# The end of a transformer layer in another order: gate products, gates and bias additions earlier, LoRA products later

**Profile.** How to read it: one execution, slowest core, us unless ns; L and a number is a source line. 1 busy time by engine, 2 the same in 40 slices (tenths; PEclk the granted TensorE clock), 3 DMA queues, 4 the chain that set the end, 5 groups by cost and what they waited for, 6 DMA issues and landing times.

```text
span 698.7 us, 11006 instructions
## 1 busy us (share of the span) xinstructions
PE 681.5 (98%) x3488; PEld 573.1 (82%) x3488; DVE 474.0 (68%) x1132; ACT 440.3 (63%) x1217; POOL 465.4 (67%) x453
## 2 busy tenths in 40 slices
PE   7999999899999999999999999999999999989987
PEld 6888888788888888888888888888888888877865
DVE  5587777677666667676767676666667676787651
ACT  3475587677666777666767676676777777653210
POOL 6486668395767767676758585858596958466600
PEclk8999999999999999999999999999999999999999
DMA  8468844413131312131213122120223130100012
GB/s 277 141 244 331 293 171 169 177 35 103 34 95 31 95 31 95 31 95 30 95 35 104 48 81 70 56 92 33 99 58 109 46 110 1 32 0 1 1 46 76
DMA packets 44025, 64.11 MB, mean 92 GB/s; under 512 B 3648, under 2 KB 24384, under 8 KB 43968
## 3 DMA queue, kind: packets, MB, share of 16 engines
q1 hardware_dynamic: 43968, 63.41, 27.6%
HBM read 43.47 MB, written 19.92 MB: 91 GB/s over the span
## 4 chain that ended last, share of the span: by engine, by line
PE 92%; DVE 2%; ACT 2%; POOL 1%; issue 1%; DMA 1%; SPq 0%; POOLq 0%; ACTq 0%
PE ob L427 9%; PE ob L428 9%; PE ob L429 9%; PE pj L429 9%; PE pj L427 9%; PE pj L428 8%; PE pv L427 5%; PE pv L429 5%; PE pv L428 5%; PE tl L517 4%; PE sc L428 3%; PE sc L427 3%; PE sc L429 3%; PE sc L502 2%; PE tu L429 1%; PE tu L427 1%
## 5 line engine op out<-in xcount | busy, mean ns | idle before, releaser
L733 ACT ACTIVATE probs<-probs,row_min 128x128 f32<-128x128 f32 x256 | 101.0, 395 | 81.3 <-DVE row_min L1092 81.3
L1050 DVE TENSOR_TENSOR pj<-pj,cos_sb 128x512 f32<-128x512 f32 x64 | 44.8, 700 | 125.6 <-ACT rope_sin L663 125.6
L883 POOL TENSOR_TENSOR rope_sin<-rope_sin,sin_sb 128x512 f32<-128x512 f32 x64 | 83.0, 1298 | 59.0 <-ACT rope_sin L663 58.9
L663 ACT ACTIVATE rope_sin<-pj 64x512 f32<-64x512 f32 x128 | 75.8, 592 | 69.7 <-PE pj L429 68.8
L898 POOL TENSOR_TENSOR pT<-pT,band_sb 128x512 fp32r<-128x512 f32 x48 | 62.1, 1294 | 82.4 <-ACT pT L663 75.7
L427 PE MATMUL pj<-xT_hi,wq_hi 128*128 128x512 f32 x256 | 104.1, 406 | 0.0
L429 PE MATMUL pj<-xT_hi,wq_lo 128*128 128x512 f32 x256 | 100.3, 392 | 0.0
L428 PE MATMUL pj<-xT_lo,wq_hi 128*128 128x512 f32 x256 | 99.9, 390 | 0.0
L427 PE MATMUL ob<-wo_hi,oT 128*128 128x512 f32 x192 | 76.0, 396 | 0.0
L428 PE MATMUL ob<-wo_lo,oT 128*128 128x512 f32 x192 | 75.4, 393 | 0.0
L429 PE MATMUL ob<-wo_hi,oT 128*128 128x512 f32 x192 | 74.7, 389 | 0.0
(11 more groups left out here) (245 smaller groups left out, 1900.9 us busy)
## 6 DMA issues: line engine op xcount, KB each, us to landing
keys<-oT SPq DMA_DIRECT2D x16, 512.0 KB, 2.7
raw<-in_wq SPq DMA_DIRECT2D x32, 256.0 KB, 2.8
k_sb<-keys SPq DMA_DIRECT2D x16, 512.0 KB, 3.5
v_sb<-values SPq DMA_DIRECT2D x32, 256.0 KB, 4.2
raw<-in_wo SPq DMA_DIRECT2D x32, 256.0 KB, 2.6
values<-pT SPq DMA_DIRECT2D x10, 512.0 KB, 4.2
values<-stage SPq DMA_DIRECT2D x6, 512.0 KB, 5.1
resid<-in_x SPq DMA_DIRECT2D x8, 256.0 KB, 5.6
```

The lines of the kernel that those rows point to most:

```text
L663: return nc.scalar.activation(dst, src, ACT.Copy)
L733: last = nc.scalar.activation(e, e, ACT.Exp, bias=row_min[:, s % SMALL, i:i + 1], scale=-1.0, accum_out=row_sum[:, s % SMALL, i:i + 1])
L883: nc.gpsimd.tensor_tensor(rope_sin[:, :], rope_sin[:, :], sin_sb[:, :], ALU.mult).then_inc(q_scaled, 1)
L1050: TT(pj_bank[s % 2][:, :], pj_bank[s % 2][:, :], cos_sb[:, :], ALU.mult).then_inc(q_turned, 1)
```

**Starting point.**

| | before |
|---|---|
| median of 3 runs | 700.36 us (699.79 to 702.85) |
| profiled execution, its time | 700.49 us |
| profiled execution, span of the core | 698.7 us |
| busy: TensorE, VectorE, ScalarE, GpSimd | 681.5, 474.0, 440.3, 465.4 us |
| granted TensorE clock, mean | 0.995 |
| first transpose of y (L560) starts | 621.04 us |
| down and gate products of one block (L572), in the chain | 0.94 us |
| first chain of gates on VectorE (L1131 to L1159) | 661.65 to 668.04 us |
| last output projection ends, first base product starts | 657.55 us |
| last LoRA product (L606) ends | 695.54 us |

**Task.**

```python
x = x + attn(layernorm(x), wq, wk, wv, wo)      # 32 heads, 8 KV heads, head size 128, RoPE,
                                                # causal window of 128 keys
y = layernorm(x)
base = y @ W_base.T + b_base
gate = softmax(y @ W_gate.T)                    # 8 experts
thr  = sigmoid(y @ W_thr + b_thr[0]) * 0.125
w = (gate - thr) * (gate >= thr);  w = w / sum(w)   # a sum of 0 counts as 1
h = einsum('nd,erd->ner', y, A_w)               # rank 16 for each expert
moe = einsum('ner,ne,eor->no', h, w, B_w) * 2.0
out = x + base + moe
```

**Patch.** On TensorE, the products of block 0 with the gates move from the end of slot 64 to its beginning, and those of blocks 1 to 3 go in front of the output projection of their slots. The base product of block 0 goes in front of the last output projection. Behind the slots, the gate products of blocks 4 to 7 stand ahead of the first LoRA products, the second LoRA transpose goes one base product earlier, and the LoRA products of blocks 4 to 7 come last. The transpose of the first y waits for one q_lo less. On ScalarE and VectorE, the first gates go in front of the last addition to the residual. On GpSimd, each bias addition goes to the beginning of a slot.

```diff
--- before.py
+++ after.py
@@ -553,7 +553,7 @@
             def transpose_y(b):
                 pe.wait_ge(y_normed, b + 1)
                 if b < 2:
-                    pe.wait_ge(q_lo_ready, SLOTS)
+                    pe.wait_ge(q_lo_ready, SLOTS - 1 + b)
                 else:
                     pe.wait_ge(y_lo_ready, b - 1)
                 for c in range(KT):
@@ -617,6 +617,8 @@
                 project_item(n)
 
             for s in range(SLOTS + TAIL):
+                if s == SLOTS:
+                    down_and_gate(0)
                 if 4 <= s < SLOTS + 4 and s % QB:
                     transpose_probs(s - 4)
                 if s + 1 < SLOTS:
@@ -625,36 +627,36 @@
                     transpose_probs(s - 4)
                 if s < SLOTS:
                     scores(s)
+                if SLOTS < s < SLOTS + 4:
+                    down_and_gate(s - SLOTS)
+                if s == SLOTS + 4:
+                    base(0)
                 if s >= 5:
                     out_projection(s - 5)
                 if 4 <= s < SLOTS + 4:
                     probs_v(s - 4)
                 for n in items_at(TICKS + s):
                     project_item(n)
-                if SLOTS <= s < SLOTS + 4:
-                    down_and_gate(s - SLOTS)
                 if SLOTS - 2 <= s < SLOTS + 4:
                     transpose_y(s - SLOTS + 2)
-            base(0)
             transpose_y(6)
             base(1)
-            transpose_y(7)
             base(2)
             transpose_lora(0)
+            transpose_y(7)
+            for b in range(QB, BLOCKS):
+                down_and_gate(b)
             for b in range(3):
                 lora(b)
-            for b in range(QB, BLOCKS):
-                down_and_gate(b)
             base(3)
             lora(3)
             base(4)
             base(5)
+            transpose_lora(1)
             base(6)
-            transpose_lora(1)
-            for b in (4, 5, 6):
+            base(7)
+            for b in range(QB, BLOCKS):
                 lora(b)
-            base(7)
-            lora(7)
 
 
         @block.scalar
@@ -817,6 +819,8 @@
                         take_item(n)
                 if SLOTS - 1 <= s:
                     y_split(s - SLOTS + 1)
+                if s == SLOTS + 4:
+                    gate_exp(0)
                 if s + 1 < SLOTS:
                     swap(s + 1)
                 for at in weights_at(TICKS + s):
@@ -835,7 +839,6 @@
                         split_item(n)
             y_split(6)
             y_split(7)
-            gate_exp(0)
             lora_copy(0)
             gate_exp(1)
             lora_copy(1)
@@ -922,6 +925,12 @@
                 pool.wait_ge(vd_hi_ready, u + 1)
                 nc.gpsimd.tensor_tensor(vd_sb[:, u % 2, 1, :, :], v_diff[:, 0, :, :], f32(vd_sb[:, u % 2, 0, :, :]),
                                         ALU.subtract).then_inc(vd_lo_ready, 1)
+
+            def add_bias(b):
+                if b == 0:
+                    pool.wait_ge(lora_bias_in, 16 * 2)
+                pool.wait_ge(y_normed, b + 1)
+                nc.gpsimd.tensor_tensor(resid[:, b, :], resid[:, b, :], bb_sb, ALU.add).then_inc(bias_added, 1)
 
             for b in range(QB):
                 block_rstd(b, b + 1)
@@ -951,6 +960,8 @@
                     q_scale(0)
 
             for s in range(SLOTS + TAIL):
+                if s >= SLOTS - 1:
+                    add_bias(s - SLOTS + 1)
                 if 4 <= s < SLOTS + 4 and s % QB:
                     own_parts(s - 4)
                 if 0 < s <= SLOTS:
@@ -973,14 +984,8 @@
                 if s - 5 >= LAST_R:
                     b = s - 5 - LAST_R
                     block_rstd(b, BLOCKS + b + 1)
-                    if b >= 2:
-                        pool.wait_ge(lora_bias_in, 16 * 2)
-                        pool.wait_ge(y_normed, b - 1)
-                        nc.gpsimd.tensor_tensor(resid[:, b - 2, :], resid[:, b - 2, :], bb_sb, ALU.add)\
-                            .then_inc(bias_added, 1)
             for b in range(BLOCKS - 2, BLOCKS):
-                pool.wait_ge(y_normed, b + 1)
-                nc.gpsimd.tensor_tensor(resid[:, b, :], resid[:, b, :], bb_sb, ALU.add).then_inc(bias_added, 1)
+                add_bias(b)
 
 
         @block.vector
@@ -1239,13 +1244,14 @@
                         add_item(n)
                 if s + 1 < SLOTS:
                     q_add(s + 1)
+                if s == SLOTS + 4:
+                    gates(0)
                 if s >= 5:
                     add_out(s - 5)
                 if s - 5 >= LAST_R:
                     dve.wait_ge(resid_added, s - 4)
                     block_moments(s - 5 - LAST_R)
             normalise_y(BLOCKS - 1)
-            gates(0)
             y_low(6)
             y_low(7)
             finish(0)
```

**Predicted.** TensorE was taken to bound the end, idle only in six waits totalling 6.6 us. Terms 1.0 + 1.2 + 2.9 = 5.1 us, less 0.2 us for the last store, left 4.9 us: 695.5 us predicted, range 694.3 to 697.4.

**Effect.** The changed kernel takes 692.93 us (median of 6 runs, 691.17 to 694.41); the kernel before, run beside it, took 701.49 us (6 runs, 699.79 to 702.85).

What follows compares the result with a forecast made beforehand.

Steps and rivals of the forecast that it cites:

- The step that failed: From the last attention slots on: TensorE never idles except in six printed waits, whose idle times were added as the gain.
- the printed 6.6 us: TensorE's six waits from the last attention slots on, together 6.6 us; the question was how much the new order fills.
- The first transpose of y ahead of the last q_lo: First wait, 1.4 us: scores behind it still need that q_lo, ending about 620.9 instead of 621.9; 1.0 us counted.
- The first gate products in front of the transpose of the last probabilities: Gate products, 0.94 us, stand before the transpose awaiting normalised probabilities; 1.2 of that wait's 1.4 us counted.
- the wait for the parts of the probabilities that GpSimd masks: TensorE's wait for GpSimd's masked parts, 0.9 us in two pieces, stays because the bias addition still runs ahead.
- The three waits around the LoRA transposes: Waits of 1.4, 0.8 and 0.7 us at the end all get TensorE work above them; 2.9 us counted.
- The last store 0.2 us later: At the end, the last four results finish 0.86 us apart, so the last store may land 0.2 us later.
- Holding back the last addition to the residual: Delaying it about 0.9 us costs nothing if the last y is normalised before its transpose, some 1.5 us to spare.
- The bias additions as a danger: Rival: 1.3 us additions, first in GpSimd slots, delay masked parts in four slots; 701.5 us, no separate chance given.

Runs made afterwards that it cites:

- the end part alone: Kernel before, with first gates ahead of the last residual addition, block 0's base product ahead of the last output projection, and gate/base/LoRA products reordered; 697.1 us, ratio 0.9936.

**Why the prediction was wrong in size, and right in most of its mechanism.**

The main cause of the measured gain is that TensorE, which bounds the end of this kernel, no longer waits in most of the places where it had waited. Distances inside the profiled executions show it: from the scores of slot 62 to the last addition of VectorE the kernel before needs 81.51 us, twice measured to the hundredth, and the changed one 74.65 us. Of these 6.86 us, 4.02 come from the new order at the very end (that part alone on the old kernel gave a distance of 77.49 us) and 2.84 from the order in the last slots (what the whole change gains beyond it, and what this part alone had gained by block 5's transpose).

The step that failed is the price of a wait. The forecast said that TensorE is never idle except in the printed waits, and added up the idle times printed beside them. By the starts of the instructions the waits cost more, the three around the LoRA transposes 3.69 us instead of 2.9 us, and two moves that cover short waits, most of them not printed, had no term. The 6.86 us alone, taken from the 700.36 us that the forecast started from, would give 693.5 us, already under the lower bound of 694.3 us.

Point by point:

- That the end is bound by TensorE: right. That its waits are the printed 6.6 us and no more: wrong. Printed with 6.6 us before, they are printed with 1.2 us after, and 6.86 us were gained.
- The first transpose of y ahead of the last q_lo (the low part of q), forecast 1.0 us: right. The next scores come 6.90 us after those of slot 62, before 7.88 us, so 0.98 us, with 0.47 us of waiting for q_lo left.
- The first gate products in front of the transpose of the last probabilities, forecast 1.2 us: 1.41 us, by the start of the transposes of the third y (17.76 us after the scores of slot 62, before 20.15 us: 2.39 us, less the 0.98).
- That the wait for the parts of the probabilities that GpSimd masks stays, as a bias addition still runs ahead of them: half right. The long one of 0.7 us stays, and in front of it GpSimd spends 1.29 us on a bias addition (633.05 us) before it masks (634.30 us), as it did before. But between the transposes of the third y and the sixth 0.45 us more are won (19.19 us, before 19.64 us). The slot part is what wins them: alone it has 19.20 us, the end part alone 19.64 us. The gate products, 0.94 us, now stand between the transpose of the probabilities and the product that needs the masked parts, which gives GpSimd more time; this reason is read from the traces and was not tested by itself. The move was in the diff and had no term in the sum.
- The three waits around the LoRA transposes, forecast 2.9 us: this is the term that failed most. The distance from the start of block 6's transposes to the last addition was 35.46 us and is 31.77 us: 3.69 us less. The waits went as forecast, but the forecast added up the idle times printed beside them. With only two of them covered, printed with 1.47 us in all, the distance from the scores of slot 62 to the last addition shrank by 2.01 us.
- The base product of block 0 ahead of the last output projection had no term: 0.33 us (5.93 us from block 5's transpose to block 6's, with the output projection and this base product between, before 6.26 us). No wait is printed there, but the output projection started 0.64 us after block 5's transposes, and the base product that follows them now starts after 0.35 us.
- The last store 0.2 us later, since the stores already filled the queues: wrong. From the start of the last addition to the end are 3.1 us in both kernels, and the DMA share is 0.84 to 0.86 from 687 to 689 us, as it was 0.84 before.
- Holding back the last addition to the residual costs nothing: right. It starts right behind the gates, at 657.2 us; the last y is ready at 661.3 us and is transposed at 662.4 us without a wait, so 1.1 us were to spare where 1.5 us were forecast.
- The bias additions as a danger, which would hold the masked parts back in four slots and give all 5 us back: no. They already stood in front of the masked parts. With them put back where they had been the distance is 74.69 us and the time 693.71 us, against 74.65 us and 692.93 us.

In numbers, 5.1 us forecast for these terms against 6.86 us: 0.8 us from the three LoRA waits, 0.2 us from the wait for the probabilities, 0.45 and 0.33 us from the two moves without a term.

Why a wait costs more than its print: before the first LoRA transpose in the old kernel the last product starts at 666.29 us and is given 0.39 us, but in a stream the next one starts 0.23 us after it. The print counts from the end, 1.41 us; the lateness of the start is 668.09 - 666.29 - 0.23 = 1.57 us. The group behind a wait is also longer, 0.66 us instead of 0.60, or 1.10 instead of 1.02. The Trainium skill, in TensorE: Matmul & The Clock Gate, Part 2: What happens when you issue a matmul, says that back-to-back products hide the drain of one under the fill of the next, and that an isolated one cannot. The traces agree, as far as the 0.39 - 0.23 = 0.16 us between a product's printed length and its distance in a stream show it. The Trainium skill's page Perfetto Trace Analysis (Tensor Engine Instruction) adds that the end of a product is computed by the profiler and not observed, one more reason to go by starts.

What stays open in part: the measured times differ by 8.6 us (7.2 to 9.0 us by the interval), the distances by 6.86. In the two profiled executions another 0.85 us lie ahead of the changed work, for TensorE reached the scores of slot 62 at 613.21 us instead of 614.06 us. This comes from the first 20 us, where the inputs arrive: one early group of products (L448, with ob) starts at 18.45 us in the changed kernel and at 19.73 us in the one before. In eight traces with the same TensorE order up to there the scores of slot 62 start between 613.18 and 614.64 us. The two that start them at 613.2 us had a granted clock of 0.66 from 10 to 15 us and of 1.00 from 15 to 20 us, the other six, at 613.98 us or later, 0.50 to 0.54 and 0.78 to 0.98. The new order is not the reason: the kernel with the slot part alone started them at 613.98 us in one execution and at 613.18 us in another, and the changed kernel with the bias additions put back at 614.11 us.

The listed mean clocks of the single executions point the same way. Of the changed kernel's six, two have 0.995 (693.47 and 694.41 us), two 0.997 (692.88 and 692.98 us), and the others 0.998 and 1.000 (692.88 and 691.17 us). Of the kernel before twelve have 0.995 (median 701.27 us), four 0.997 (median 700.15 us) and none more. At equal mean clock the kernels are thus 7.3 and 7.2 us apart, near the 6.86 us. Why the changed kernel's executions started better more often, and whether that was chance, was not settled; and the mean clock is not the whole account, since one execution with the end part alone lists 0.945 and took no longer than the others. A fall of the clock at the waits of the old kernel would be another way, but neither of its two traces has one.

**What to carry to other kernels.**

Price a wait of the engine that bounds the stretch by starts: the start after the wait, less the start before it, less their distance in an undisturbed stream. Here this was 0.2 to 0.3 us per wait more than the idle time printed, and 3.7 us instead of 2.9 us for three of them. Look for late starts where no wait is printed, too.

Moves of this kind don't add up. The part in the slots (gate products earlier, one transpose of y earlier) gained 2.84 us up to block 5's transpose, but alone it kept 1.93 us at best, since the moved gate products uncovered a wait of 0.97 us in front of the last output projection. The other part puts a base product in that place and covers it again. When work is moved away to fill one gap, look at what it had been hiding where it was.

To judge a change of 1% at the end of a kernel, compare distances inside the trace from a point ahead of the change. The one used here was 81.51 us in both traces of the kernel before, while its six times beside the changed kernel spread over 3 us.

A wait of 0.7 us for the masked parts is left in the changed kernel, behind a bias addition of 1.29 us on GpSimd. Masking first and adding the bias afterwards is the next thing to try here; no run shows what it gives.

**What the runs showed of the hardware that was not expected.**

With the part in the slots alone (gate products and one transpose of y earlier, the end as before), the kernel had in one profiled execution two waits of 1.42 and 0.78 us with only four transposes between them. Behind them the granted clock fell from 1.00 to 0.50, that is from 2.4 to 1.2 GHz, for about 3.5 us, and three LoRA products took 4.34 us instead of 2.65 us. In a second execution of the same kernel, with waits of 1.43 and 0.78 us in the same place, the clock stayed at 1.00. The two differ by 1.67 us in the distance from the scores of slot 62 to the last addition (81.25 and 79.58 us). Both traces of the kernel before have waits of 1.41 and 0.78 us in this place too, and no fall. So the clock fell behind such waits in one trace of four. The Trainium skill, in TensorE: Matmul & The Clock Gate (What's actually happening), says that the clock follows a free-running watch over the engine's activity, and that the number of slow products at the start of one and the same kernel therefore differs from run to run. The fall seen here lies at the end of a kernel, but that it came in one execution and not in the other is in line with it.
